# Expert products of a mixture-of-experts stage from hi and lo parts, split by ScalarE and VectorE in place

### What is the reference?

```python
E, C = 128, 128                       # x: (4, 2048, 512), we: (128, 512, 512)
xt = x.reshape(-1, d)
logits = xt @ wg
gates = softmax(logits)
...
buf = buf.at[idx1].add(xt * v1[:, None])
buf = buf.at[idx2].add(xt * v2[:, None])
yb = jnp.einsum('ecd,edf->ecf', buf.reshape(E, C, d), we).reshape(E * C, d)
y = (g1 * v1)[:, None] * yb[idx1] + (g2 * v2)[:, None] * yb[idx2]
...
x = x + attention(xn) + moe(xn)
```

### What does the change do?

The transposed rows and the weights of each expert are split into a hi part, rounded to the fp32r format by a ScalarE copy, and a lo part, the difference, by VectorE. The lo part of the weights overwrites the loaded weights; the hi part has two buffers of its own. The product becomes twelve fp32r matmuls (hi*hi, hi*lo, lo*hi over four slices of the contraction). ScalarE rounds the weights and rows of expert n+1 before it copies the result of expert n. The results are stored by SyncE's queue instead of ScalarE's, each behind the load that its product released. Several tiles are placed over others to make room.

```diff
--- before.py
+++ after.py
@@ -135,10 +135,21 @@
         ga = sb("ga", [P, NT])
         gb = sb("gb", [P, NT])
         gc = sb("gc", [P, NT])
-        wexp = sb("wexp", [P, EB, KT, D])
+        with ExitStack() as raw_expert:
+            wexp = sb("wexp", [P, EB, KT, D], F32, raw_expert)
+        wexp_lo = sb("wexp_lo", [P, EB, KT, D], F32R)
         idx_now = sb("idx_now", [P, EB], I32)
         rows = sb("rows", [P, EB, D])
-        xT1 = sb("xT1", [P, 2, KT, P])
+        with ExitStack() as plain_tiles:
+            xT1 = sb("xT1", [P, 2, KT, P], F32, plain_tiles)
+        rowsT_hi = sb("rowsT_hi", [P, 2, KT, P], F32R)
+        with ExitStack() as id_tiles:
+            ids_second = sb("ids_second", [P, CAP], F32, id_tiles)
+            ids = sb("ids", [P, CAP], F32, id_tiles)
+        with ExitStack() as out_tiles:
+            oT_hi = sb("oT_hi", [P, KT, P], F32R, out_tiles)
+            oT_lo = sb("oT_lo", [P, KT, P], F32R, out_tiles)
+        rowsT_lo = sb("rowsT_lo", [P, 2, KT, P], F32R)
         tmp8 = sb("tmp8", [P, 2, TB])
         ysb = sb("ysb", [P, EB, D])
 
...
@@ -193,14 +201,14 @@
         xT_hi = sb("xT_hi", [P, 2, KT, 2 * P], F32R)
         xT_lo = sb("xT_lo", [P, 2, KT, 2 * P], F32R)
         v_sb = sb("v_sb", [P, 4, D])
-        v_change = sb("v_change", [P, 2, D])
         xa3 = sb("xa3", [P, 2, 2, D])
         acc = sb("acc", [P, 4, D])
+        with ExitStack() as expert_hi:
+            wexp_hi = sb("wexp_hi", [P, 2, KT, D], F32R, expert_hi)
+        v_change = sb("v_change", [P, 2, D])
         probs = sb("probs", [P, 2, 4 * P])
         pT_all = sb("pT_all", [P, 2, 4 * P])
         pT_prev = sb("pT_prev", [P, 2, 4 * P])
-        oT_hi = sb("oT_hi", [P, KT, P], F32R)
-        oT_lo = sb("oT_lo", [P, KT, P], F32R)
         nmx = sb("nmx", [P, 2, 4])
         psum_row = sb("psum_row", [P, 2, 4])
         rsum = sb("rsum", [P, 2, 4])
@@ -233,7 +241,9 @@
         nmax_made, z_made, gate_made, gate_exp = sem("nmax_made"), sem("z_made"), sem("gate_made"), sem("gate_exp")
 
         wexp_in, rows_in, ysb_out = sems("wexp_in", EB), sems("rows_in", EB), sems("ysb_out", EB)
-        idx_copied, rowsT_done, rowsT_made = sem("idx_copied"), sem("rowsT_done"), sem("rowsT_made")
+        idx_copied, rowsT_done = sem("idx_copied"), sem("rowsT_done")
+        rowsT_rounded, rowsT_split = sem("rowsT_rounded"), sem("rowsT_split")
+        wexp_rounded, wexp_split = sem("wexp_rounded"), sem("wexp_split")
         y_done, y_copied, routing_made = sem("y_done"), sem("y_copied"), sem("routing_made")
 
         xa3_in, acc_in, acc_out = sems("xa3_in", 2), sems("acc_in", 4), sems("acc_out", 4)
@@ -332,10 +342,12 @@
                     n = i * EB + b
 
                     wait(sp, y_done, n + 1)
-                    load_expert(n + EB, b)
-
-            with sp.Fori(0, NE - 1) as i:
-                expert_loads(i)
+                    if not is_last(i, NE):
+                        load_expert(n + EB, b)
+                    wait(sp, y_copied, n + 1)
+                    sp.dma_start(yb_rows[bass.ds(n * P, P), :], ysb[:, b, :]).then_inc(ysb_out[b], 16)
+
+            repeated(sp, NE, expert_loads)
 
             routed(sp)
 
@@ -670,18 +682,23 @@
 
             def rows_transposed(n, b, i):
                 wait(pe, rows_in[b], i * 16 + 16)
-                wait(pe, rowsT_made, n - 1)
+                wait(pe, rowsT_split, n - 1)
                 for k in range(KT):
                     ins = nc.tensor.transpose(t_ps[b % 2][:, k * P:(k + 1) * P], strided(rows[:, b, :], k), ident[:, :])
                 ins.then_inc(rowsT_done, 1)
 
             def expert_product(n, b, i):
-                wait(pe, rowsT_made, n + 1)
-                wait(pe, wexp_in[b], i * 16 + 16)
+                wait(pe, rowsT_split, n + 1)
 
                 wait(pe, y_copied, n - 1)
                 for k in range(KT):
-                    ins = mm(y_ps[b % 2][:, :], rowsT[:, b % 2, k, :], wexp[:, b, k, :], start=(k == 0), stop=(k == KT - 1))
+                    if k % 2 == 0:
+                        wait(pe, wexp_split, n * 2 + k // 2 + 1)
+                    rows_hi, rows_lo = rowsT_hi[:, b % 2, k, :], rowsT_lo[:, b % 2, k, :]
+                    w_hi, w_lo = wexp_hi[:, b % 2, k, :], wexp_lo[:, b, k, :]
+                    mm(y_ps[b % 2][:, :], rows_hi, w_hi, start=(k == 0), stop=False)
+                    mm(y_ps[b % 2][:, :], rows_hi, w_lo, start=False, stop=False)
+                    ins = mm(y_ps[b % 2][:, :], rows_lo, w_hi, start=False, stop=(k == KT - 1))
                 ins.then_inc(y_done, 1)
 
             rows_transposed(0, 0, 0)
@@ -888,7 +905,7 @@
                 for j in range(TB):
                     n = g * TB + j
                     wait(act, z_made, n + 1 - TB)
-                    sc.activation(junk_z[:, j, :], logit_now[:, h, j, :], ACT.Exp, bias=nmax[:, bass.ds(n, 1)],
+                    sc.activation(junk[:, j, :], logit_now[:, h, j, :], ACT.Exp, bias=nmax[:, bass.ds(n, 1)],
                                   scale=ir2[:, bass.ds(n, 1)], accum_out=zsum[:, bass.ds(n, 1)]).then_inc(z_made, 1)
 
             root_of(0)
@@ -912,14 +929,27 @@
             sc.activation(gb[:, :], ga[:, :], ACT.Exp).then_inc(gate_exp, 1)
 
 
+            def round_expert(n, b, i):
+                wait(act, wexp_in[b], i * 16 + 16)
+                wait(act, y_done, n - 1)
+                for c in range(2):
+                    half = slice(2 * c, 2 * c + 2)
+                    sc.activation(wexp_hi[:, b % 2, half, :], wexp[:, b, half, :], ACT.Copy).then_inc(wexp_rounded, 1)
+
+            def round_rows(n, b):
+                wait(act, rowsT_done, n + 1)
+                wait(act, y_done, n - 1)
+                sc.activation(rowsT_hi[:, b % 2, :, :], t_ps[b % 2][:, :], ACT.Copy).then_inc(rowsT_rounded, 1)
+
             def expert_body(i):
                 for b in range(EB):
                     n = i * EB + b
+                    if not (is_last(i, NE) and b == EB - 1):
+                        round_expert(n + 1, (b + 1) % EB, i + (b + 1) // EB)
+                        round_rows(n + 1, (b + 1) % EB)
                     wait(act, y_done, n + 1)
                     wait(act, ysb_out[b], i * 16)
                     sc.activation(ysb[:, b, :], y_ps[b % 2][:, :], ACT.Copy).then_inc(y_copied, 1)
-                    wait(act, y_copied, n + 1)
-                    act.dma_start(yb_rows[bass.ds(n * P, P), :], ysb[:, b, :]).then_inc(ysb_out[b], 16)
 
             def round_weights(c):
 
@@ -938,6 +968,10 @@
 
             for j in range(TB):
                 act.wait_ge(xpx_out[j], 16 * NB)
+            act.wait_ge(idx_made, 1)
+            act.wait_ge(z_made, NT)
+            round_expert(0, 0, 0)
+            round_rows(0, 0)
             expert_body(0)
             for c in range(KT + 1):
                 expert_body(c + 1)
@@ -1159,9 +1193,14 @@
             def expert_body(i):
                 for b in range(EB):
                     n = i * EB + b
-                    wait(dve, rowsT_done, n + 1)
-                    wait(dve, y_done, n - 1)
-                    ve_.tensor_copy(rowsT[:, b % 2, :, :], t_ps[b % 2][:, :].rearrange("p (k c) -> p k c", k=KT)).then_inc(rowsT_made, 1)
+                    for c in range(2):
+                        half = slice(2 * c, 2 * c + 2)
+                        wait(dve, wexp_rounded, n * 2 + c + 1)
+                        ve_.tensor_tensor(wexp_lo[:, b, half, :], wexp[:, b, half, :], wexp_hi[:, b % 2, half, :].bitcast(F32),
+                                          ALU.subtract).then_inc(wexp_split, 1)
+                    wait(dve, rowsT_rounded, n + 1)
+                    ve_.tensor_tensor(rowsT_lo[:, b % 2, :, :], t_ps[b % 2][:, :].rearrange("p (k c) -> p k c", k=KT),
+                                      rowsT_hi[:, b % 2, :, :].bitcast(F32), ALU.subtract).then_inc(rowsT_split, 1)
 
             def early_expert_body(i):
                 expert_body(i)
```

More of the change, by code:

```diff
@@ L177, in telephone_moe @@
         nbias_x = early_sb("nbias_x", [P, TB])
-        junk_z = early_sb("junk_z", [P, TB, P])
         count_own = early_sb("count_own", [P, 1])
-        ids_second = early_sb("ids_second", [P, CAP])
-        ids = early_sb("ids", [P, CAP])
         nmax = early_sb("nmax", [P, NT])
-        rowsT, xa1, xp1 = xT1, (rows, xa_odd), ysb
+        xa1, xp1 = (rows, xa_odd), ysb
         y1, y2 = rows[:, 0:2, :], rows[:, 2:4, :]
```

### Where does the old version spend its time?

One profiled execution on the slowest core, in us unless ns is written; L12 is line 12 of the kernel. 1 busy time (PEld: TensorE's weight loads), 2 busy tenths in 40 slices (PEclk: granted clock), 3 DMA queues, 4 the chain that ended last, 5 costly groups with the idle time before them and its releaser, 6 DMA issues.

```text
span 2012.5 us, 45979 instructions
## 1 busy us (share of the span) xinstructions
PE 1896.0 (94%) x14613; PEld 1376.7 (68%) x14628; DVE 1230.1 (61%) x2452; ACT 954.7 (47%) x3135; POOL 1081.2 (54%) x1242
## 2 busy tenths in 40 slices
PE   4767689999999998999999999999999999999996
PEld 4666645555455556777877877877777777777874
DVE  5677623322311114777777777777777777777775
ACT  4665623111111113555555556556555555555554
POOL 4333332222222222666766767766666666766765
PEclk8877889999999999999999999999999999999998
DMA  9686379999999992121121121121122122222211
GB/s 339 215 286 222 113 271 405 403 402 404 386 400 409 398 404 102 58 91 61 59 89 57 63 88 58 63 84 62 63 76 70 63 70 72 67 65 75 68 55 35
DMA packets 113131, 340.59 MB, mean 169 GB/s; under 512 B 14016, under 2 KB 14016, under 8 KB 96576
## 3 DMA queue, kind: packets, MB, share of 16 engines
q1 hardware_dynamic: 74176, 239.37, 31.5%
q0 software_dynamic: 20480, 67.13, 10.4%
q10 hardware_dynamic: 18432, 33.56, 4.3%
HBM read 256.12 MB, written 83.89 MB: 169 GB/s over the span
## 4 chain that ended last, share of the span: by engine, by line
PE 41%; issue 26%; POOL 25%; ACT 3%; DVE 2%; POOLq 1%; DMA 1%; ACTq 0%; SPq 0%; DVEq 0%
PE score_ps L684 22%; POOL probs L482 13%; PE bank L705 6%; POOL rows L508 5%; PE score_ps L609 4%; POOL v_change L493 3%; PE score_ps L675 3%; POOL pT_prev L487 2%; PE bank L643 1%; PE bank L785 1%; PE score_ps L753 1%; PE bank L775 1%; ACT junk_z L891 1%; PE score_ps L600 1%; POOLq L39 1%
## 5 line engine op out<-in xcount | busy, mean ns | idle before, releaser
L993 ACT ACTIVATE probs<-merged,nmx 128x128 f32<-128x128 f32 x1024 | 399.2, 391 | 170.0 <-DVE nmx L1264 166.7
L684 PE MATMUL score_ps<-wexp,xT 128*128 128x512 f32 x1024 | 462.4, 595 | 1.5 <-DVE xT L1164 1.5
L487 POOL TENSOR_TENSOR pT_prev<-pT_all,keep_prev 128x512 f32<-128x512 f32 x256 | 299.6, 1170 | 273.7 <-ACT pT_all L972 273.6
L482 POOL TENSOR_TENSOR probs<-probs,rsum 128x512 f32<-128x512 f32 x256 | 315.6, 1233 | 40.7 <-DVE rsum L1273 40.7
L1164 DVE COPY xT<-score_ps 128x512 f32<-128x512 f32 x128 | 88.4, 692 | 382.8 <-PE score_ps L675 382.6
L684 PEld LDWEIGHTS score_ps<-wexp,xT 128*128 128x128 f32 x1024 | 187.1, 193 | 186.8 <-issue 186.8
L705 PE MATMUL bank<-xT_hi,wqkv_hi 128*128 128x256 f32 x1024 | 300.4, 293 | 2.7 <-DVE xT_lo L1233 2.4
L972 ACT ACTIVATE pT_all<-bank 128x512 f32<-128x512 f32 x256 | 153.0, 598 | 300.8 <-PE bank L785 300.2
L705 PE MATMUL bank<-xT_hi,wqkv_lo 128*128 128x256 f32 x1024 | 289.4, 283 | 0.0
L705 PE MATMUL bank<-xT_lo,wqkv_hi 128*128 128x256 f32 x1024 | 289.0, 282 | 0.0
L920 ACT ACTIVATE ysb<-score_ps 128x512 f32<-128x512 f32 x128 | 76.3, 596 | 417.4 <-PE score_ps L684 417.4
(11 more groups left out here) (160 smaller groups left out, 3270.8 us busy)
## 6 DMA issues: line engine op xcount, KB each, us to landing
wexp<-in_L_ffn_we SPq DMA_DIRECT2D x128, 1024.0 KB, 7.9
yb_rows<-ysb ACTq DMA_DIRECT2D x128, 256.0 KB, 7.7
x<-in_L_attn_x SPq DMA_DIRECT2D x64, 256.0 KB, 3.4
xpx_rows<-ysb SPq DMA_DIRECT2D x64, 256.0 KB, 2.7
xa<-xa_rows SPq DMA_DIRECT2D x32, 512.0 KB, 5.1
acc<-xpx_rows SPq DMA_DIRECT2D x64, 256.0 KB, 4.9
out<-acc SPq DMA_DIRECT2D x64, 256.0 KB, 2.2
xa_rows<-rows SPq DMA_DIRECT2D x32, 256.0 KB, 3.0
```

The costliest lines, as they stand in the source:

```text
L482: gp.tensor_tensor(part, part, rsum[:, s % 2, :].unsqueeze(2).to_broadcast([P, 4, P]), ALU.mult).then_inc(probs_scaled, 1)
L487: gp.tensor_tensor(pT_prev[:, s % 2, :], pT_all[:, s % 2, :], keep_prev[:, :], ALU.mult).then_inc(pT_made, 1)
L684: ins = mm(y_ps[b % 2][:, :], rowsT[:, b % 2, k, :], wexp[:, b, k, :], start=(k == 0), stop=(k == KT - 1))
L993: ins = sc.activation(probs[:, s % 2, hh * P:(hh + 1) * P], merged[:, s % 2, hh * P:(hh + 1) * P], ACT.Exp, bias=nmx[:, s % 2, hh:hh + 1], ...
```

### How long did it take before?

| What | Value |
|---|---|
| Time, median of 3 runs | 2014.75 us (2012.81 to 2015.79) |
| The profiled execution | 2014.45 us, span 2012.5 us |
| Busy share of the span | TensorE 94%, VectorE 61%, ScalarE 47%, GpSimd 54% |
| Expert products, L684 | 462.4 us of TensorE records |
| Copy of transposed rows, L1164, VectorE, 512 columns | 692 ns each, 128 of them |
| Copy of the result, L920, ScalarE, 512 columns | 596 ns each, 128 of them |
| Scaling of 512 columns of the attention weights, L931, ScalarE | 721 ns each |
| `second_base` of one tile, L1156, VectorE | 347 + 83 ns |
| Granted TensorE clock, 120 to 200 us, TensorE busy share 0.73 | 0.79 of full speed |
| Weights of one expert, 1 MB, issue to landing | 7.9 us, median |
| Result of one expert, 256 KB, issue to landing | 7.7 us, median |

### What was predicted before the run?

The prediction took a ScalarE-VectorE chain over every second expert to bound the expert stage. Chain pace +9, attention-weight splitting +15 and second-base work +11 us made 2014.75 + 35 = 2050 us, range 2008 to 2100.

### What happened to the run time?

New time over old: 1.0216, so slower.

The changed kernel takes 2057.31 us (median of 4 runs, 2055.57 to 2060.24) against 2014.14 us for the kernel before on the same chip: slower, ratio 1.0216 with a 95% interval of 1.02 to 1.0231. The profiled executions have spans of 2058.2 and 2012.5 us.

What follows compares the result with a forecast made beforehand.

Steps and rivals of the forecast that it cites:

- the main thought: Expert stage: ScalarE and VectorE form a chain over every second expert, 7.95 us, with no slack to hide other work.
- the chain's pace: Expert stage: rounding, subtraction, rows, products, copy and hand-overs take 3.98 us an expert, +9 us over 128 experts.
- VectorE's second-base work: Expert stage: sixteen bodies of this VectorE work are no longer hidden, 0.7 us each, +11 us.
- TensorE's new pace: Expert stage: twelve split products take 2.8 us; with the transposes TensorE needs about 3.3 us for an expert.
- Splitting the attention weights in the chain: Expert stage: ScalarE's splitting of four slices and a fifth is no longer hidden, +15 us.
- the clock: TensorE: gaps may lower its granted clock, 0.79 in the first stage; widens the range upward, no size given.
- The way to a faster kernel: Expert stage: cheap hand-overs and 1 us copies leave the DMA pace, about 3.75 us, giving 2000 us; faster had chance 0.14.

### Why was the prediction right, and which of its terms were not?

Predicted were 2050 us (2008 to 2100) for the changed kernel; it took 2057.31 us against 2014.14. Direction and range held, and so did the main thought, that ScalarE and VectorE would form the chain and stop hiding other work. The sum came so near partly by luck. Of its 35 us, 20 were for two terms that cost nearly nothing (the chain's pace, +9, and VectorE's second-base work, +11). Terms of about 25 us were missing from it (gates and slots 6.6, the store's queue 7.9, placement 4.9, late weights about 6). The stage was given as 268 to 742 us; by the trace of the kernel before the last result copy ends at 766.6 us, and no term rests on it.

**The main cause.** The change takes TensorE from 3.9 to 3.27 us an expert, but ties ScalarE and VectorE to every expert: rounding of the weights (2.00 us), last subtraction (1.2), row split (0.7), product (2.8), result copy (0.6) and hand-overs (about 0.5) form a ring of about 7.8 us over two experts, since there are two buffers of hi weights. The pace is 3.91 us an expert, no better than before; that the two are alike to the hundredth is chance, since TensorE set the old one and the ring the new one. With half the bytes loaded it stayed at 3.91; with the rows split ahead of the weights it fell to 3.76 and the kernel to 2025.48 us, 32 us less. So nothing is gained, and work that had been hidden in idle time of ScalarE and VectorE now stops the experts: splitting the attention weights +20.1 us, making gates and slots +6.6 us. The rest of the 45.7 us between the two profiled executions is late weights behind expert 65 (+5.9), the store's new queue at the end of the experts (+7.9) and the new placement of tiles in attention (+4.9).

**TensorE's new pace, predicted 3.3 us.** Right: 3.27 where nothing else held it.

**The chain, predicted 3.98 us an expert and +9 us.** Right as the limit, over-sized: 3.91, and so 0 us. Rounding takes 1.05 us a half, 1.00 from start to start, and not 1.1. Late weights were missing from the sum. They cost +5.9 us behind expert 65, where ScalarE waits 8.9 us for them; with half of them loaded this stretch takes 245.4 us, as in the kernel before. Two other kernels that load all bytes lose only 2.4 and 3.4 us in it, so the size varies.

**Splitting the attention weights in the chain, predicted +15 us.** Right in mechanism, a little small: +20.1 us, and 18.9 of them went when this work was moved behind the experts. ScalarE is held for 3.2 us by each of four slices and for 1.8 by the fifth, close to the 3.3 and 2 predicted. Two things were missing. Four products ran partly at the lower clock and took 4.4 to 4.6 us instead of 3.05, 5.6 us together; the prediction had named the clock for its range and not in its sum. And VectorE's subtractions for the same weights, 9.3 us, were put at nothing, though VectorE is in the chain: behind the last of them, with no such work on ScalarE, TensorE waits 2.73 us. How much of the 20.1 us they make by themselves was not separated. The first of the four slow products has a granted clock of 0.63 over its length, behind a wait of 2.95 us. The section "Why this matters for your kernels" of the page "TensorE: Matmul & The Clock Gate" of the Trainium skill says that idle gaps between bursts of matmuls bring the clock down; the trace agrees, with 0.63 after 2.95 us of waiting; but after waits of 2.20 and 2.25 us before two other products the clock stayed full.

**VectorE's second-base work, predicted +11 us.** Wrong. Experts 33 to 61, in bodies of four that all end with it, take 110.5 us against 109.3 before, and 109.5 with half the loads: 0.2 us for seven bodies. Four of its instructions start 0.28 us apart, so they take 1.1 us and not the 1.7 that the sum of busy and read-out times gave; they fit in VectorE's wait for the next rounding (24.8 us in 100 us or 25 experts, so 1 us an expert).

**Gates and slots.** Missing. The same argument, work of VectorE that was hidden and is in the chain now, holds for the 22 steps behind expert 63. They take 6.3 us in one piece: +6.6 us. Spread in pairs over the later experts they cost next to nothing: the stretch fell from 24.0 to 15.8 us, and the experts that now carry them took no longer than in the changed kernel.

**The store on SyncE.** Missing; the prediction has no word on it. SyncE takes its work in order, and the last store waits for the last result copy; attention's first loads are issued behind it. Timeline of the kernel after, end of the experts:

```profile
794.62 5.17 SPq L348 DMA_DIRECT2D yb_rows<-ysb  x2
...
798.78 0.60 ACT L952 ACTIVATE ysb<-score_ps 128x512 f32<-128x512 f32 x1 [4.24 <-PE score_ps L701]
800.33 0.91 SPq L355 DMA_DIRECT2D xa<-xa_rows  x2
...
804.18 1.95 PE L734 MATMUL bank<-ident,xa 128*128 128x128 f32 x8 [5.43 <-DMA xa<-xa_rows]
```

and of the kernel before:

```profile
765.84 1.12 PE L717 MATMUL bank<-ident,xa 128*128 128x128 f32 x8
766.04 0.60 ACT L920 ACTIVATE ysb<-score_ps 128x512 f32<-128x512 f32 x1 [2.84 <-PE score_ps L684]
```

Before, TensorE went from the last product straight to attention's transposes. After, it waits 5.43 us for a load and then runs at half clock. The stretches 804 to 812 us of the kernel after and 765 to 775 us of the kernel before:

```profile
804.00:812.00 8.00, 6.32 (x28) 5.98 (x29) 1.38 (x2) 1.58 (x3) 0.00 (x0) 0.50 0.54 196
```

```profile
765.00:775.00 10.00, 7.84 (x60) 7.21 (x59) 1.71 (x3) 2.45 (x5) 0.00 (x0) 1.00 0.38 133
```

Together +7.9 us. With the stores back on ScalarE 6.4 of them went; but then the store's 0.61 us of ScalarE stood in the chain, an expert took 4.3 us, and the kernel 2092.91 us.

**Placement.** Missing, +4.9 us in attention, whose code is unchanged. The kernel before with the new placement alone has the same 0.36 us more in sixteen blocks, outside five places where it waited for instructions.

**The way to a faster kernel, 2000 us at a DMA pace of 3.75 us.** That pace is real: 3.76 us at 418 GB/s once the rows are split first. The changed kernel's chain does not reach it. With the rows first the extra work is caught up, as this way supposed: the experts take 495.1 us against 497.1 before. The kernel still takes 2025.48 us, 0.43% more than before (0.29 to 0.58%), because of two terms that nobody had counted, the step to attention (+7.7) and attention under the new placement (+5.0). No run has the rows first and these two put right.

### What carries over to other kernels?

When a change takes work off the busiest engine and gives it to idle ones, add up the chain from buffer to buffer and not the busy shares: ScalarE and VectorE were busy for about three quarters of the time and still set the pace. Then list everything that these engines do beside the main loop, since each piece that was free before now stops the loop, here for about its full length, unless it is short enough for a gap. Let the parts that the next engine needs first be made first; that reordering alone was worth 32 us here. And look at what a queue has to issue next behind a store that waits for the end of a stage.

### What did the hardware show beside?

The placement of tiles in SBUF changed the time of unchanged instructions: with the q, k and x tiles 4096 bytes further up, the tiles `oT_hi` and `oT_lo` moved ahead of them and `v_change` moved behind `acc`, sixteen blocks of attention take 76.27 us instead of 75.91. Which of these moves does it was not tried. And one build of a kernel whose loop had run without a break fetched instructions again in five places (67 packets instead of 22), at 6.1 to 6.9 us each, which a single time would have put down to the edit. The granted clock did not fall after every wait of TensorE: waits of 2.2 to 2.9 us stood before slow products and before products at full clock, and how many of them were slow differed between kernels with the same instructions there.
